# The expert stage of a routed feed-forward layer: 39 unrolled tiles, layer 1 of the next tile ahead of layer 2, b2 carried in the w2 rows, tiles taken in turn from two halves

## The diff under test

The loop over pairs goes: every engine has all 39 tiles written out. On TensorE, layer 1 of tile n + 1 and the turn of tile n + 2 stand ahead of layer 2 of tile n, and layer 2 waits for both halves of mid before it begins. VectorE puts out tile n - 1 behind its work on mid of tile n. GpSimd fetches w1 of tile n + 2 first, then its rows, then w2 of tile n + 1, then scatters tile n - 1. b2 is repeated over the 128 rows of its expert in HBM and is one more block of columns of w2, so its own gather goes. The sorted tiles are split in two halves of 20 and 19: even turns take tiles 0, 1, 2, ..., odd turns 20, 21, 22, ....

```diff
 W1COLS = KT * FF + FT
+W2COLS = FT * DM + DM
+RUNS = SEGS // 2
 
 
 DCON = {}
...
-        w2s = sb("w2s", [P, 2, FT, DM])
-        b2s = sb("b2s", [P, 2, DM])
+        w2s = sb("w2s", [P, 2, FT + 1, DM])
...
         def tiles(eng, step):
 
-            full = (ETILES - 2) // 2
-            for q in range(2):
-                step(0, q, True)
-            with eng.Fori(1, full) as j:
-                step(j, 0, True)
-                step(j, 1, True)
-            for n in range(2 * full, ETILES):
-                step(n // 2, n % 2, n + 2 < ETILES)
+            for n in range(ETILES):
+                step(n // 2, n % 2, n)
 
...
             dve.wait_ge(tokens_full, 1)
-            settle(v.tensor_scalar(rec[:, :, 0], EO[1][:, 0:ETILES], float(TOK), None, ALU.add))
+            for run in range(2):
+                n = (ETILES + 1 - run) // 2
+                ins = v.tensor_scalar(rec[:, run::2, 0], EO[1][:, run * RUNS:run * RUNS + n], float(TOK), None, ALU.add)
+            settle(ins)
             for q in range(2):
                 v.tensor_scalar(gix[:, q, 0:1], rec[:, q, 0:1], 0.0, None, ALU.add).then_inc(gix_ready[q], 1)
 
-            def tile(j, q, more):
-
-                dve.wait_ge(rows_in[q], reads(j, 16, 16))
-                dve.wait_ge(b2_in[q], reads(j, 16, 16))
-                freed(dve, ot_ready[q], j, 2)
-                v.tensor_tensor(resb[:, q, :], rows[:, q, DM:2 * DM], b2s[:, q, :], ALU.add)\
-                 .then_inc(resb_ready[q], 1)
+            def put_out(j, q):
+                dve.wait_ge(l2_full[q], reads(j, 1, 1))
+                freed(dve, scattered[q], j, 16)
+                v.tensor_scalar(sid[:, q, :], rec[:, bass.ds(2 * j + q, 1), 0], 0.0, None, ALU.add)\
+                 .then_inc(ot_ready[q], 1)
+                dve.wait_ge(resb_ready[q], reads(j, 1, 1))
+                v.tensor_tensor(ot[:, q, :], EO[q][:, 0:DM], resb[:, q, :], ALU.add).then_inc(ot_ready[q], 1)
+
+            def tile(j, q, n):
 
                 dve.wait_ge(l1_full[q], reads(j, 2, 2))
                 for f in range(FT // 2, FT):
@@ -1578,19 +1578,20 @@
                                           0.0, ALU.add, ALU.max)
                 ins.then_inc(mid_dve[q], 1)
 
-                if more:
+                dve.wait_ge(rows_in[q], reads(j, 16, 16))
+                dve.wait_ge(w2_in[q], reads(j, 16, 16))
+                freed(dve, ot_ready[q], j, 2)
+                v.tensor_tensor(resb[:, q, :], rows[:, q, DM:2 * DM], w2s[:, q, FT, :], ALU.add)\
+                 .then_inc(resb_ready[q], 1)
+                if n is None or n + 2 < ETILES:
                     dve.wait_ge(w1_in[q], reads(j, 16, 16))
-                    dve.wait_ge(w2_in[q], reads(j, 16, 16))
                     v.tensor_scalar(gix[:, q, :], rec[:, bass.ds(2 * j + q + 2, 1), :].rearrange("p a c -> p (a c)"),
                                     0.0, None, ALU.add).then_inc(gix_ready[q], 2)
-                dve.wait_ge(l2_full[q], reads(j, 1, 1))
-                dve.wait_ge(resb_ready[q], reads(j, 1, 1))
-                freed(dve, scattered[q], j, 16)
-                v.tensor_scalar(sid[:, q, :], rec[:, bass.ds(2 * j + q, 1), 0], 0.0, None, ALU.add)\
-                 .then_inc(ot_ready[q], 1)
-                v.tensor_tensor(ot[:, q, :], EO[q][:, 0:DM], resb[:, q, :], ALU.add).then_inc(ot_ready[q], 1)
+                if n != 0:
+                    put_out(j - 1 + q, 1 - q)
 
             tiles(dve, tile)
+            put_out((ETILES - 1) // 2, (ETILES - 1) % 2)
 
         @block.tensor
         def _(pe):
...
-            def tile(j, q, more, last=False):
+            def layer1(j, q):
                 pe.wait_ge(turned_out[q], reads(j, 1, 1))
                 pe.wait_ge(w1_in[q], reads(j, 16, 16))
                 for half in range(2):
@@ -1616,17 +1617,22 @@
                                             w1s[:, q, k * FF + ff * P:k * FF + (ff + 1) * P], znT2[:, q, k, :],
                                             start=(k == 0), stop=(k == KT - 1))
                     ins.then_inc(l1_full[q], 1)
-                if not last:
-                    turn(j + q, 1 - q)
+
+            def layer2(j, q):
                 pe.wait_ge(w2_in[q], reads(j, 16, 16))
                 pe.wait_ge(mid_act[q], reads(j, 1, 1))
+                pe.wait_ge(mid_dve[q], reads(j, 1, 1))
                 freed(pe, ot_ready[q], j, 2)
                 for f in range(FT):
-                    if f == FT // 2:
-                        pe.wait_ge(mid_dve[q], reads(j, 1, 1))
                     ins = pe.matmul(EO[q][:, 0:DM], mid[:, q, f, :], w2s[:, q, f, :], start=(f == 0), stop=(f == FT - 1))
                 ins.then_inc(l2_full[q], 1)
 
+            def tile(j, q, n):
+                if n is None or n + 1 < ETILES:
+                    layer1(j + q, 1 - q)
+                if n is None or n + 2 < ETILES:
+                    turn(j + 1, q)
+                layer2(j, q)
 
             for t in range(TILES):
                 if t % 8 == 0:
@@ -1634,8 +1640,10 @@
                 ins = pe.matmul(EO[1][:, 0:SEGS], at_row[:, t, :], at_tile[:, t, :], start=(t == 0),
                                 stop=(t == TILES - 1))
             ins.then_inc(tokens_full, 1)
-            turn(0, 0)
-            tiles(pe, lambda j, q, more: tile(j, q, more, isinstance(j, int) and 2 * j + q == ETILES - 1))
+            for q in range(2):
+                turn(0, q)
+            layer1(0, 0)
+            tiles(pe, tile)
 
         @block.scalar
         def _(act):
...
-            def tile(j, q, more):
+            def tile(j, q, n):
 
                 act.wait_ge(l1_full[q], reads(j, 2, 1))
                 for f in range(FT // 2):
                     ins = act.activation(mid[:, q, f, :], EH[2 * q][:, f * P:(f + 1) * P], ACT.Relu,
                                          bias=w1s[:, q, KT * FF + f:KT * FF + f + 1])
                 ins.then_inc(mid_act[q], 1)
-                if more or not isinstance(j, int) or 2 * j + q + 1 < ETILES:
+                if n is None or 0 < n and n + 1 < ETILES:
                     turned_to(j + q, 1 - q)
 
-            turned_to(0, 0)
+            for q in range(2):
+                turned_to(0, q)
             tiles(act, tile)
 
         @block.gpsimd
@@ -1677,8 +1686,14 @@
                 gather(w1s[:, q, :], w1b, gix[:, q, 1:2], w1_in[q], E * P - 1)
 
             def fetch_w2(j, q):
-                gather(w2s[:, q, :, :].rearrange("p f d -> p (f d)"), w2t, gix[:, q, 1:2], w2_in[q], E * P - 1)
-                gather(b2s[:, q, :], b2, gix[:, q, 2:3], b2_in[q], E - 1)
+                gather(w2s[:, q, :, :].rearrange("p f d -> p (f d)"), w2b, gix[:, q, 1:2], w2_in[q], E * P - 1)
+
+            def scatter(j, q):
+                pool.wait_ge(ot_ready[q], reads(j, 2, 2))
+                freed(pool, scattered[1 - q], j + q, 16)
+                pool.sem_inc(p_gate, 1)
+                gp.indirect_dma_start(out, bass.IndirectOffsetOnAxis(sid[:, q, 0:1], 0), ot[:, q, :], None,
+                                      bounds_check=TOK - 1, oob_is_err=False).then_inc(scattered[q], 16)
 
             for q in range(2):
                 pool.wait_ge(gix_ready[q], 1)
@@ -1687,26 +1702,24 @@
             for q in range(2):
                 fetch_rows(0, q)
 
-            def tile(j, q, more):
-                if more:
+            def tile(j, q, n):
+                if n is None or n + 2 < ETILES:
+                    pool.wait_ge(l1_full[q], reads(j, 2, 2))
+                    pool.wait_ge(mid_act[q], reads(j, 1, 1))
+                    pool.wait_ge(mid_dve[q], reads(j, 1, 1))
+                    pool.wait_ge(gix_ready[q], reads(j + 1, 2, 2))
+                    fetch_w1(j + 1, q)
                     pool.wait_ge(turned[q], reads(j, 1, 1))
                     pool.wait_ge(resb_ready[q], reads(j, 1, 1))
                     fetch_rows(j + 1, q)
-
-                    pool.wait_ge(l1_full[q], reads(j, 2, 2))
-                    pool.wait_ge(mid_act[q], reads(j, 1, 1))
-                    pool.wait_ge(mid_dve[q], reads(j, 1, 1))
-                    fetch_w1(j + 1, q)
-                    pool.wait_ge(l2_full[q], reads(j, 1, 1))
-                    fetch_w2(j + 1, q)
-                pool.wait_ge(ot_ready[q], reads(j, 2, 2))
-
-                freed(pool, scattered[1 - q], j + q, 16)
-                pool.sem_inc(p_gate, 1)
-                gp.indirect_dma_start(out, bass.IndirectOffsetOnAxis(sid[:, q, 0:1], 0), ot[:, q, :], None,
-                                      bounds_check=TOK - 1, oob_is_err=False).then_inc(scattered[q], 16)
+                if n is None or 0 < n < ETILES - 1:
+                    pool.wait_ge(l2_full[1 - q], reads(j - 1 + q, 1, 1))
+                    fetch_w2(j + q, 1 - q)
+                if n != 0:
+                    scatter(j - 1 + q, 1 - q)
 
             tiles(pool, tile)
+            scatter((ETILES - 1) // 2, (ETILES - 1) % 2)
             for q in range(2):
```

(9 more changed lines are left out.)

## What the kernel has to compute

```python
hn2 = _layernorm(x, ln2_g, ln2_b).reshape(-1, h)
logits = hn2 @ gate_w + gate_b
idx = jnp.argmax(logits, axis=-1)
mid = jax.nn.relu(jnp.einsum('th,ehf->etf', hn2, w1) + b1[:, None, :])   # E = 8, F = 1024, h = 256
y = jnp.einsum('etf,efh->eth', mid, w2) + b2[:, None, :]
moe = y[idx, jnp.arange(hn2.shape[0])]
return x + moe.reshape(b, s, h)
```

## The kernel as it stood

| what | value |
|---|---|
| median of 3 runs | 1405.8 us (1400.51 to 1406.14) |
| span of the profiled execution | 1443.4 us |
| PE busy | 1296.1 us (90%) |
| DVE busy | 942.6 us (65%) |
| ACT busy | 854.2 us (59%) |
| POOL busy | 682.9 us (47%) |
| software queue q0 (the gathers and scatters) | 18096 packets, 53.19 MB |
| highest rate of any of 40 slices | 202 GB/s |

### One profiled run, no edit

One profiled execution on the slowest core, in us unless ns is written; L12 is line 12 of the kernel. 1 busy time (PEld: TensorE's weight loads), 2 busy tenths in 40 slices (PEclk: granted clock), 3 DMA queues, 4 the chain that ended last, 5 costly groups with the idle time before them and its releaser, 6 DMA issues. The chain is left out here.

```text
span 1443.4 us, 27529 instructions
## 1 busy us (share of the span) xinstructions
PE 1296.1 (90%) x7138; PEld 922.7 (64%) x7138; DVE 942.6 (65%) x6185; ACT 854.2 (59%) x2061; POOL 682.9 (47%) x816
## 2 busy tenths in 40 slices
PE   7868799999999999999999999989828888888886
PEld 6445665666667567576566666655417778877775
DVE  4878979987997996997998899444162222222221
ACT  2335588788697787878878879778611222222221
POOL 3566373553555456346356355320133556655553
PEclk9989999999999999999999999999857999999998
DMA  5210651641842663374274174185132552554451
GB/s 183 86 54 37 155 97 41 166 90 37 180 97 63 129 133 78 85 158 83 73 157 93 35 179 92 42 202 90 44 108 85 179 172 66 195 194 154 154 178 23
DMA packets 104988, 161.15 MB, mean 112 GB/s; under 512 B 35058, under 2 KB 58232, under 8 KB 100760
## 3 DMA queue, kind: packets, MB, share of 16 engines
q1 hardware_dynamic: 86760, 106.51, 31.6%
q0 software_dynamic: 18096, 53.19, 11.6%
HBM read 161.81 MB, written 46.53 MB: 144 GB/s over the span
## 5 line engine op out<-in xcount | busy, mean ns | idle before, releaser
L1013 ACT ACTIVATE pt<-fr 128x512 f32<-128x512 f32 x512 | 277.0, 617 | 25.7 <-PE fr L613 22.5
L1244 DVE CUSTOM_DVE_ANT_0 over<-fr,over 128x256 f32<-128x256 f32 x512 | 198.0, 419 | 85.8 <-ACT over L1023 79.2
L1023 ACT ACTIVATE over<-fr 128x256 f32<-128x256 f32 x512 | 178.7, 391 | 52.9 <-PE fr L613 48.5
L613 PE MATMUL fr<-qs,ks 128*128 128x512 f32 x512 | 189.1, 452 | 3.7 <-DMA qs<-cT 1.3
L613 PE MATMUL fr<-ks,qs 128*128 128x256 f32 x512 | 170.0, 350 | 7.7 <-DVE nmax L1244 3.7
L1358 POOL TENSOR_TENSOR m<-m,e 128x1024 f32<-128x1024 f32 x32 | 75.9, 2370 | 184.9 <-DVE m L1180 184.9
L613 PEld LDWEIGHTS fr<-qs,ks 128*128 128x128 f32 x512 | 87.1, 188 | 86.5 <-issue 50.5
L613 PE MATMUL fr<-kd,qs 128*128 128x256 f32 x512 | 137.0, 282 | 0.0
L814 PE MATMUL ob<-pt,v 128*32 128x512 f32 x1024 | 136.4, 605 | 0.6 <-ACT pt L1013 0.5
L613 PEld LDWEIGHTS fr<-ks,qs 128*128 128x128 f32 x512 | 97.1, 190 | 43.6 <-DVE nmax L1244 25.0
L613 PE MATMUL xs<-VW,pT 128*128 128x256 f32 x512 | 120.0, 389 | 1.8 <-issue 1.7
(11 more groups left out here) (211 smaller groups left out, 2943.7 us busy)
## 6 DMA issues: line engine op xcount, KB each, us to landing
parts_d<-parts SPq DMA_DIRECT2D x32, 512.0 KB, 4.2
ks<-parts_d SPq DMA_DIRECT2D x128, 128.0 KB, 3.9
qs<-parts_d SPq DMA_DIRECT2D x128, 128.0 KB, 4.1
xy_d<-xy SPq DMA_DIRECT2D x32, 256.0 KB, 4.0
kd<-diff_d SPq DMA_DIRECT2D x128, 64.0 KB, 4.0
xyf<-xy_d SPq DMA_DIRECT2D x32, 256.0 KB, 4.2
rows_d<-row SPq DMA_DIRECT2D x32, 256.0 KB, 3.4
diff_d<-diff SPq DMA_DIRECT2D x16, 256.0 KB, 2.3
```

The source lines that it names most:

```text
L613: return pe.matmul(o, l, r, start=first, stop=last)
L1013: act.activation(pt[:, t % 2, h, :], fr_bank(b, "st", 16 * g + n)[:, :], ACT.Exp, scale=D ** -0.5)\
L1023: act.activation(over[:, (16 * g + n + 64 * b) % NREL, :], fr_bank(b, "fs", 16 * g + n)[:, S // 2:S], ACT.Relu)\
L1244: v.tensor_tensor_reduce(rest, fr_bank(b, "fs", 16 * g + n)[:, 0:S // 2], rest, 1.0, -BIG, ALU.add, ALU.max, nmax[:, g % 2, 4 * h + t:4 * ...
```

## A guess before measuring

The prediction took TensorE to bound the expert stage, the only one the change acts on. It summed -40 + 9 + 1.3 = about -29 us, off 1405.8 us, and predicted 1378 us, range 1362 to 1394.

## Measured

New time over old: 1.0253, so slower.

| | median | runs |
|---|---|---|
| before | 1403.15 us | 4 (1399.31 to 1406.14) |
| changed | 1438.35 us | 4 (1437.89 to 1440.77) |

The ratio is 1.0253 (95% interval 1.0227 to 1.0278): the change makes the kernel 35 us slower. The profiled execution of the changed kernel took 1438.7 us with a span of 1436.9 us, so its trace is of a usual execution. That of the kernel before, from which the rows ahead of the prediction come, has a span of 1443.4 us where the timed runs took about 1403 us: it recorded an execution about 40 us longer than a usual one.

The account below looks back on a forecast made before the run.

Parts of the forecast that it names:

- 40 us of gaps gone: Expert stage, TensorE: idle time in the middle of layer 2, waiting for VectorE's half of mid, disappears over 39 tiles, -40 us.
- 9 us more at changes of weights: Where an expert changes: 21 us of stall in the new order against the 12 us of before, +9 us.
- 1.3 us for a second turn at the start: Start of the expert stage: a second turn there adds 1.3 us.
- About 52 us of the stage are gaps of TensorE, 40 of them for mid, and these go: Expert stage: 337 us against 285 us at full rate; 40 us of waits for mid go, the rest is weight changes.
- Layer 1 of the next tile in between makes mid ready in time: TensorE's new order: mid is done some 5 us before layer 2 wants it.
- Without the loop the gaps do not come back: Tiles written out: the 1.80 us of the odd gaps should not come back.
- the way to the other side: Strongest case against: late rows plus fetch stalls from straight code give all gain back, about 1415 us; slower had chance 0.04.
- rows late by 1.5 us or so on every tile: Part of the case against a gain: the rows gather lands late on every tile by 1.5 us or so.
- The rows arrive 7.1 us after layer 1 of the tile two before, where TensorE wants them at 7.3 us: Rows gather behind w1: started about 3.6 us after layer 1, takes 3.48 us to the turn, just in time.
- 3 us at each change of weights: Where an expert changes: 1.05 MB of w1 ahead of the rows and b2 inside w2 holding VectorE, 3 us each.
- The halves save 9 us: Alternate halves of the sorted tiles cut weight changes from 14 to 7, giving 21 us of stall against 12 before.

## Review

### Why the prediction was wrong

The forecast was 1378 us (1362 to 1394), some 29 us faster; the kernel took 1438.35 us, 35 us slower than the 1403.15 us of before. The main cause is that VectorE writes the indices of the next gathers only behind a wait for the w2 gather. That wait stood there before too, but the new order brings it 3.1 us behind the start of that gather in an ordinary tile, where it was 10.7 us. A w2 gather took up to 7.6 us in the changed kernel and up to 9.4 us in the kernel before, so the wait was over in time before and is not now. With the wait moved off the path the changed kernel took 1411.3 us, 27 us less. The second cause is that GpSimd gathers w1 ahead of the rows: with the rows first the changed kernel took 1426.8 us, 12 us less, and with both undone 1398.8 us, which is 4 us faster than before.

The sum had three terms: 40 us of gaps gone, 9 us more at changes of weights, 1.3 us for a second turn at the start. That is 29.7 us and so 1376 us, where 1378 was written. Without the 40 us the same sum says 10 us slower; the other 25 us are late rows and a low clock, which it held too small or did not have.

- **About 52 us of the stage are gaps of TensorE, 40 of them for mid, and these go.** This is the step that failed first. The gaps of 1.80 us and 0.26 us in each pair of tiles were real in the trace that was read, but that trace had a span of 1443.4 us, where the timed runs took about 1403 us. A second trace of the same kernel (span 1400.4 us) has 7.24 us to a tile and no wait for mid at all: from the start of the first layer 1 at 1098.04 to the end of the last layer 2 at 1388.8 it is 290.7 us, against the 285 us of full rate. There were 5 or 6 us to win, not 52. The excess of the span over the median (1443.4 against 1405.8 us, 38 us) was in the table ahead of the prediction and is nearly the 40 us of gaps that were to go; it should have been read as a sign that the gaps belonged to that one execution.
- **Layer 1 of the next tile in between makes mid ready in time.** True, and worth nothing: VectorE and ScalarE had mid ready in time in the old order too, in a usual execution.
- **Without the loop the gaps do not come back.** A usual execution with the loop has no such gaps. The kernel before with only its tiles written out took 1403.6 us against 1403.4, so the fetch stalls that the prediction named as part of the way to the other side are not there either. The other part, rows late by 1.5 us or so on every tile, came true in kind: 19 waits for rows, 34.6 us in all, 4.7 of them for the very first.
- **The rows arrive 7.1 us after layer 1 of the tile two before, where TensorE wants them at 7.3 us.** This was the right place to look, and it was sized too kindly. In an ordinary tile of the changed kernel layer 1 ended at 1206.8; the rows gather started at 1210.77 and the turn could begin at 1214.85, 8.0 us after it, where TensorE was ready at 1214.4. The gather took 4.08 us from start to turn where 3.48 us was used, and started a few tenths later than the 3.6 us assumed. In the second trace of before, the rows gather started 2.3 us after layer 1 instead of 4, so the change spent the slack. Swapping only the two gathers in the kernel before made it 15 us slower (1419.1 us), with waits for rows up from 7.4 to 19.6 us. The Trainium skill, in "DMA: Bandwidth & Descriptors", section "SWDGE vs HWDGE vs iDMA", says that of queues or contexts for the DMAs that GpSimd issues only one is allocated. The traces agree as far as they go: the profile has all gathers on one queue, and in the changed kernel the longest rows gather took 6.7 us to land with w1 ahead and 4.5 us with the rows ahead, at a median of 3.4 us in both. In the kernel before it was 7.0 us with w1 ahead and 5.6 us with the rows ahead.
- **3 us at each change of weights.** The term was mis-sized, and its mechanism only half seen. With the tiles in plain order the changed kernel took 1474.6 us, 36 us more for 8 more changes: 4.5 us each, as an average that has the low clock in it. b2 inside w2 was named as something that holds VectorE, but not what follows: the next indices stand behind the residual add on VectorE, so w1 and rows of later tiles are late as well. In the kernel before VectorE waited for a b2 gather too, 26.2 us in all, but ahead of its half of mid, where most of that time would have gone on the wait for layer 1. In one change VectorE was idle for 3.81 us in front of that add, GpSimd for 6.84 us in front of the next w1, and the w2 gather took 7.6 us to land.
- **The halves save 9 us.** They save 36 us in the new order, but of a cost that the new order made; the old order with halves was not run. In the second trace of the kernel before, all changes together, twice as many, left TensorE less than 5 us of waits.
- **What was not in the sum at all: the clock.** Six layers 2 behind waits for rows took 5.3 us instead of 3.6 us, 10 us in all. The granted clock was 0.68 over such a stretch and 1.00 right after it. The Trainium skill, in "TensorE: Matmul & The Clock Gate", section "HAM oscillation — how this bites in real kernels", says that a TensorE that waits for DMA falls to half rate, and that the next group of matmuls then starts there. The trace of the changed kernel agrees: 3.65 us of idle time stood ahead of the 5.35 us. It does not happen behind every such wait: in the changed kernel with its loop put back a layer 2 ran in 3.62 us right behind a wait of 3.69 us.

The account closes on the two traces of usual executions. From the first matmul of the sorting (1064.29 before, 1065.60 changed) to the start of the last layer 2 (1385.30, 1424.99) it is 321.0 us before and 359.4 us changed, 38.4 us more. The waits for rows are 34.6 - 7.4 = 27.2 us of it, the layers 2 at the low clock 10 us; 1.2 us is left over.

Open stays which of two waits for w2 weighs more, that of the residual add, which needs b2, or that which stood ahead of the indices all along: the run that freed VectorE took both off the path at once. Why the first trace of the kernel before was 40 us longer is open too. In it VectorE and ScalarE began on TensorE's results up to 2.7 us late, with no releaser on the core.

### What to carry to other kernels

Hold the span of a trace against the timed median before reading gaps out of it. If the two differ by about the gain that the gaps promise, look for those gaps in a second trace first, since closing them may win nothing. When a change reorders the work around gathers or folds one into another, follow the index from the engine that writes it: an index written behind a wait for a transfer makes every later gather wait for that transfer, and the cost lands on the engine that waits for the last of them, several tiles on. Of the gathers that one engine issues in order, the one with the least slack goes first.

### What the runs showed of the hardware

- A gather of which every index is out of bounds still costs a full issue: GpSimd is busy 0.99 to 1.04 us with each plus 0.3 us before the next, and the shortest landing is 2.1 us. So a skipped w1 delays the rows behind it by 1.3 us in every tile, although it moves nothing.
- A wait of TensorE can cost more than itself. In the changed kernel six waits of 2.33 to 3.66 us were each followed by a layer 2 of 5.3 us for 3.6. It is not fixed by the length alone: in the changed kernel with its loop back a layer 2 ran in 3.62 us right behind a wait of 3.69 us, and another took 5.32 us behind a wait of 2.04 us.
- Writing a loop of 17 pairs of tiles out in full made no difference that could be measured (ratio 1.0001, 0.9984 to 1.0018).
